# Unread matmuls around the first raw scores, maxima on partitions of their own, and a rotation of three score banks shared with the turned maxima

### Which function is being tuned?

```python
# part one, on x of shape (2, 2048, 256), H = 16 heads of 64
x = x + linear_attention(layernorm(x)) @ Wo
x = layernorm(x0 + x + gelu(layernorm(x) @ Wf1) @ Wf2)
# part two, H = 16 heads, 8 values of query, key and value per head
Q, K, V = x @ q_w + q_b, x @ k_w + k_b, x @ v_w + v_b
scores = einsum('bhsk,bhtk->bhst', Q[..., :8], K) / sqrt(8)
attn = softmax(scores, axis=-1)
ao = einsum('bhst,bhtv->bhsv', attn, V)
# then the output projection, a router with the top 2 of 8 experts, the experts and a last layernorm
```

### Which lines change?

- Raw products contract over 96 partitions instead of 72, and shifted products over 128 instead of 96. The maxima's three rows move from partitions 72 to 74 to partitions 96 to 98; the keys' minus ones and the queries' zeros are set on partitions 64 to 127.
- The shifted scores rotate through three banks for the whole stage, and the turned maxima take a turn in the same rotation (`score_slot`, `turn_slot`, `wait_for_slot`). The bank that the turned maxima had to themselves is gone, and so are the four banks at the end. The spread denominators use half of a raw buffer.
- Unread products: four fp32 ones of 512 columns in the last step of part one ahead of the turning of the normed rows, six of the same shape at the end of part one, one bf16 product after every second raw product from the fourth on in the lead, and four before the first turning of maxima.

```diff
@@ clear_stacks @@
-                    pool.memset(ks[64:ROWS, h, :].bitcast(F32), TWO_MINUS_ONES).then_inc(hand.k_minus, 1)
+                    pool.memset(ks[64:P, h, :].bitcast(F32), TWO_MINUS_ONES).then_inc(hand.k_minus, 1)
-                pool.memset(qs[64:ROWS, :, :].bitcast(F32), 0.0).then_inc(hand.q_clear, 1)
+                pool.memset(qs[64:P, :, :].bitcast(F32), 0.0).then_inc(hand.q_clear, 1)
@@ part one, TensorE @@
-            def keep_busy(n):
-
-                pe.wait_ge(hidden_ready, STEPS * FC)
+            def keep_busy(n, moving, into):
+
                 for _ in range(n):
-                    pe.matmul(A[0][:, :], kw[:, 0, :], feat_own[:, 0, :], start=True, stop=True)
+                    pe.matmul(into[:, :], kw[:, 0, :], moving[:, 0, :], start=True, stop=True)
...
+                if last:
+                    keep_busy(4, feat3, A[1])
                 for c in range(DC):
                     turn_norm(1, g, c, x3)
...
             own_queries_early()
-            keep_busy(3)
+            pe.wait_ge(hidden_ready, STEPS * FC)
+            keep_busy(3, feat_own, A[0])
             turn_last()
             own_queries()
             project(A[0][:, :], lambda c: kw[:, c, :], lambda c: feat3[:, c, :], proj_full)
             last_values()
+            keep_busy(6, feat3, U)
@@ the rotation @@
-TAIL = H * KEY_TILES - LEAD - GROWTH + PARTIALS
+RAMP_FILL, TURN_FILL = 1, 4
+def turned_ahead_of(r):
+
+    quad, i = divmod(r, PARTIALS)
+    grows = quad % 2 and quad // 2 < GROWTH
+    k = quad * PARTIALS + LEAD + min(quad // 2, GROWTH) + (0, 1, 3, 5 if grows else 4)[i]
+    return sum(TG * RAWS * (g + 1) + 2 * after(g) - 1 < k for g in range(GROUPS))
+def score_slot(r):
+
+    return r + turned_ahead_of(r)
+def turn_slot(g):
+
+    return g + sum(turned_ahead_of(r) <= g for r in range(H * KEY_TILES))
...
-        S2 = [ps(f"shifted{i}", [P, 512]) for i in range(2)]
+        S2 = [ps(f"shifted{i}", [P, 512]) for i in range(3)]
         AV = ps("av", [P, 512])
-        SPREAD = ps("spread_den", [P, 512])[0:EARLY, :]
-        TR = SPREAD[0:PARTS * TG * NT, 0:P // 2].bitcast(BF16)
+        SPREAD = S1[1][0:EARLY, 512:1024]
+        def turned_tops(g):
+            return S2[turn_slot(g) % 3][0:PARTS * TG * NT, 0:P // 2].bitcast(BF16)
...
         def score_bank(r):
-            if r < TAIL:
-                return S2[r % 2][:, :]
-            return (S2[0][:, :], S2[1][:, :], S1[1][:, 0:512], S1[1][:, 512:1024])[r % 4]
+            return S2[score_slot(r) % 3][:, :]
@@ softmax stage, TensorE @@
+            def keep_busy(n, rows, h):
+
+                for _ in range(n):
+                    pe.matmul(S2[1][:, :], ks[0:rows, h % KEY_SETS, 0:P], qs[0:rows, h % KEY_SETS, :], start=True, stop=True)
...
-                last = pe.matmul(S1[unit % 2][:, part * 512:(part + 1) * 512], qs[0:STACK, h % KEY_SETS, tile * P:(tile + 1) * P],
-                                 ks[0:STACK, h % KEY_SETS, quarter * 512:(quarter + 1) * 512], start=True, stop=True)
+                last = pe.matmul(S1[unit % 2][:, part * 512:(part + 1) * 512], qs[0:ROWS, h % KEY_SETS, tile * P:(tile + 1) * P],
+                                 ks[0:ROWS, h % KEY_SETS, quarter * 512:(quarter + 1) * 512], start=True, stop=True)
...
+            def wait_for_slot(n):
+
+                for g in range(GROUPS):
+                    if turn_slot(g) == n - 3:
+                        pe.wait_ge(rows_ready, g + 1)
+                for r in range(H * KEY_TILES):
+                    if score_slot(r) == n - 3:
+                        pe.wait_ge(exp_done, r + 1)
+
             def turn_tops(g):
+                if g == 0:
+                    keep_busy(TURN_FILL, ROWS, 0)
                 pe.wait_ge(tops_ready, g + 1)
...
+                wait_for_slot(turn_slot(g))
+                pe.transpose(turned_tops(g), top_parts[:, :, :].rearrange("p i c -> p (i c)"), identb[:, :]).then_inc(tops_turned, 1)
...
-                if r >= TAIL + 4:
-                    pe.wait_ge(exp_done, r - 3)
-                elif r >= TAIL + 2:
-                    pe.wait_ge(raw_taken, H * UNITS)
-                elif r >= 2:
-                    pe.wait_ge(exp_done, r - 1)
-                pe.matmul(score_bank(r), ks[0:ROWS, h % KEY_SETS, c * P:(c + 1) * P], qs[0:ROWS, h % KEY_SETS, :],
+                wait_for_slot(score_slot(r))
+                pe.matmul(score_bank(r), ks[:, h % KEY_SETS, c * P:(c + 1) * P], qs[:, h % KEY_SETS, :],
                           start=True, stop=True).then_inc(shifted_full, 1)
...
             for k in range(LEAD):
                 raw_and_turn(k)
+                if k % 2 and k >= 3:
+                    keep_busy(RAMP_FILL, ROWS, 0)
```

More of the change, by code:

```diff
@@ L1349, in load_shift @@
                 sp.wait_ge(rows_ready, g + 1)
-                sp.dma_start(qs[STACK:STACK + PARTS, g % KEY_SETS, :].rearrange("r (q s) -> r q s", s=P),
+                sp.dma_start(qs[ROWS:ROWS + PARTS, g % KEY_SETS, :].rearrange("r (q s) -> r q s", s=P),
                              top_rows[:, g % 2, :]).then_inc(shift_ld[g % 2], 16)
@@ L1472, in take_rows @@
                     v.wait_ge(shift_ld[g % 2], g // 2 * 16)
-                v.tensor_copy(top_rows[:, g % 2, :], TR[:, :]).then_inc(rows_ready, 1)
+                v.tensor_copy(top_rows[:, g % 2, :], turned_tops(g)).then_inc(rows_ready, 1)
             def early_outputs():
@@ L1565, in raw @@
                     pe.wait_ge(raw_taken, unit - 1)
-                last = pe.matmul(S1[unit % 2][:, part * 512:(part + 1) * 512], qs[0:STACK, h % KEY_SETS, tile * P:(tile + 1) * P],
-                                 ks[0:STACK, h % KEY_SETS, quarter * 512:(quarter + 1) * 512], start=True, stop=True)
+                last = pe.matmul(S1[unit % 2][:, part * 512:(part + 1) * 512], qs[0:ROWS, h % KEY_SETS, tile * P:(tile + 1) * P],
+                                 ks[0:ROWS, h % KEY_SETS, quarter * 512:(quarter + 1) * 512], start=True, stop=True)
                 if part:
                     last.then_inc(raw_full, 1)
+            def wait_for_slot(n):
[5 more added lines that the diff above has]
+                        pe.wait_ge(exp_done, r + 1)
             def turn_tops(g):
+                if g == 0:
+                    keep_busy(TURN_FILL, ROWS, 0)
                 pe.wait_ge(tops_ready, g + 1)
-                if g:
-                    pe.wait_ge(rows_ready, g)
-                else:
+                if g == 0:
                     pe.wait_ge(b_made, 2)
-                pe.transpose(TR[:, :], top_parts[:, :, :].rearrange("p i c -> p (i c)"), identb[:, :]).then_inc(tops_turned, 1)
+                wait_for_slot(turn_slot(g))
+                pe.transpose(turned_tops(g), top_parts[:, :, :].rearrange("p i c -> p (i c)"), identb[:, :]).then_inc(tops_turned, 1)
             def raw_and_turn(k):
@@ L1645, in _ @@
             pe.wait_ge(den_ready, 1)
-            pe.wait_ge(rows_ready, GROUPS)
+            pe.wait_ge(raw_taken, H * UNITS)
             pe.matmul(SPREAD, heads[:, :], den[:, 0, :], start=True, stop=True).then_inc(den_spread, 1)
[L1648 to L1653, removed]
             sum_last(0)
             weigh(H * QUADS - 1)
-            keep_busy(2)
+            pe.wait_ge(exp_done, H * KEY_TILES)
+            keep_busy(2, P, H - 1)
             sum_last(1)
-            keep_busy(4)
+            keep_busy(4, P, H - 1)
             pe.wait_ge(last_ready, LATE_HEADS)
```

### What does the profiler show before the change?

How to read it: one execution, slowest core, us unless ns; L and a number is a source line. 1 busy time by engine, 2 the same in 40 slices (tenths; PEclk the granted TensorE clock), 3 DMA queues, 4 the chain that set the end, 5 groups by cost and what they waited for, 6 DMA issues and landing times. The chain is left out here.

```text
span 836.3 us, 13402 instructions; the slowest of 8 cores (833.4 to 836.3 us)
## 1 busy us (share of the span) xinstructions
PE 792.9 (95%) x5282; PEld 561.4 (67%) x5282; DVE 503.0 (60%) x951; ACT 356.6 (43%) x604; POOL 166.2 (20%) x249
## 2 busy tenths in 40 slices
PE   3899999999999999999999897799999999999997
PEld 2688878898878888889889693122222222279997
DVE  5744564554554654664543557768888888376555
ACT  1731144611263512263422221267777777742121
POOL 2452020003020000010300001047888000200001
PEclk9999999999999999999999999599999999999999
DMA  7410000004010000010000011233443111200000
GB/s 192 132 52 27 1 30 23 1 2 9 2 63 20 1 1 2 13 45 1 29 2 1 1 46 55 75 117 89 134 144 92 28 40 26 54 1 1 1 1 26
DMA packets 20733, 32.98 MB, mean 39 GB/s; under 512 B 7633, under 2 KB 13993, under 8 KB 20417
## 3 DMA queue, kind: packets, MB, share of 16 engines
q0 software_dynamic: 4832, 16.46, 7.4%
q1 hardware_dynamic: 14399, 15.31, 6.6%
q10 hardware_dynamic: 1440, 0.36, 0.3%
HBM read 27.43 MB, written 4.57 MB: 38 GB/s over the span
## 5 line engine op out<-in xcount | busy, mean ns | idle before, releaser
L1459 DVE TENSOR_REDUCE tops<-raw 128x1 f32<-128x1024 f32 x128 | 151.8, 1219 | 35.2 <-PE raw L1566 35.1
L1543 ACT ACTIVATE pt<-shifted 128x512 f32<-128x512 f32 x242 | 133.0, 598 | 45.1 <-PE shifted L1596 44.0
L1566 PE MATMUL raw<-ks,qs 72*128 72x512 bf16 x256 | 94.2, 411 | 11.4 <-DVE tops L1459 4.8
L1596 PE MATMUL shifted<-qs,ks 96*128 96x512 bf16 x242 | 93.8, 394 | 0.6 <-ACT pt L1543 0.5
L1596 PEld LDWEIGHTS shifted<-qs,ks 96*128 96x128 bf16 x242 | 23.1, 98 | 94.5 <-ACT pt L1543 71.4
L971 PE MATMUL num_den<-vt,work 128*128 128x65 f32 x512 | 70.6, 262 | 0.0
L1607 PE MATMUL av<-pt,v_all 128*9 128x512 f32 x512 | 67.8, 602 | 0.1
L971 PEld LDWEIGHTS num_den<-vt,work 128*128 128x128 f32 x512 | 67.0, 191 | 0.2
L857 PE MATMUL upd<-wo,work 128*128 128x256 f32 x256 | 58.1, 380 | 0.8 <-ACT work L778 0.8
L857 PEld LDWEIGHTS upd<-wo,work 128*128 128x128 f32 x256 | 47.6, 190 | 8.3 <-issue 1.4
L901 PE MATMUL acc<-wv,feat_parts 128*128 128x512 f32 x192 | 52.5, 409 | 0.0
(11 more groups left out here) (243 smaller groups left out, 1376.8 us busy)
## 6 DMA issues: line engine op xcount, KB each, us to landing
w_in<-in_L_ffn_w POOLq DMA_DIRECT2D x16, 512.0 KB, 5.2
ks<-k_parts SPq DMA_DIRECT2D x12, 288.0 KB
x<-in_x POOLq DMA_DIRECT2D x4, 512.0 KB, 4.5
x<-in_L_attn_Wf POOLq DMA_DIRECT2D x4, 512.0 KB, 4.2
x_norm<-in_x POOLq DMA_DIRECT2D x3, 512.0 KB, 5.2
k_parts<-parts SPq DMA_DIRECT2D x12, 128.0 KB, 2.4
qs<-q_parts SPq DMA_DIRECT2D x15, 72.0 KB
kT<-in_L_attn_Wk SPq DMA_DIRECT2D x1, 1024.0 KB, 10.8
```

Source lines behind the costliest of these rows:

```text
L1459: v.tensor_reduce(tops[:, g % 2, tile, half:half + 1], S1[u % 2][:, :], axis=AX.X, op=ALU.max)\
L1543: s.activation(pt[:, r % (2 * PARTIALS), :], score_bank(r), ACT.Exp, scale=KPH ** -0.5).then_inc(exp_done, 1)
L1566: last = pe.matmul(S1[unit % 2][:, part * 512:(part + 1) * 512], qs[0:STACK, h % KEY_SETS, tile * P:(tile + 1) * P], ks[0:STACK, h % KEY_S ...
L1596: pe.matmul(score_bank(r), ks[0:ROWS, h % KEY_SETS, c * P:(c + 1) * P], qs[0:ROWS, h % KEY_SETS, :], start=True, stop=True).then_inc(shift ...
```

### How fast was the old version?

| what | value |
|---|---|
| median of 3 runs | 839.01 us (838.96 to 840.67) |
| the profiled execution's own time | 838.08 us |
| span of its slowest core (core 2) | 836.3 us; all cores 833.4 to 836.3 |
| TensorE (PE) busy | 792.9 us, 95% of the span |
| VectorE (DVE) busy | 503.0 us, 60% |
| ScalarE (ACT) busy | 356.6 us, 43% |
| raw products (L1566) | 256, 94.2 us, 411 ns each |
| shifted products (L1596) | 242 recorded, 93.8 us, 394 ns each |
| maxima (L1459) | 128, 151.8 us, 1219 ns each |
| exponentials (L1543) | 242 recorded, 133.0 us, 598 ns each |
| mean granted TensorE clock, all cores | 0.978 to 0.983 |

### What happened to the run time?

Run time stayed within half a per cent, down by 0.28%.

The changed kernel takes 837.86 us (median of 20 runs, 836.29 at the least) where the kernel before takes 840.74 in the same series. The ratio is 0.9972, 95% interval 0.9965 to 0.998: faster by 2.4 us of 839.01, about half of the 4.8 us forecast. The profiled execution took 837.49 us, its slowest core (core 1) spans 835.7 us.

What follows compares the result with a forecast made beforehand. TensorE was taken to set the pace around the change, at half clock for 26 us. Terms +0.3 - 5.3 - 0.9 + 0.9 - 1 + 1 = -5.0 gave 834.0 us; predicted 834.2, between 831.5 and 840.2.

Steps and rivals of the forecast that it cites:

- the end with three banks: End of the softmax stage, where ScalarE is busy 16.40 of 17.24 us: three banks instead of four cost about +1 us.
- the start of the stage: Between the parts: six unread fp32 products, 5.2 us in all, overhang the wait by about 1 us; counted as +0.3.
- the quads: First three quads of shifted products behind the lead: 13.75 us, about 8.5 at full clock; -5.3 us if the clock holds.
- The clock falls in the empty wait between the two parts: TensorE has nothing to run for 4.23 us; the clock then falls to 0.50; six unread products bridge the empty stretch.
- More partitions cost nothing per column.: Raw and shifted products over more partitions: no cost per column, and no term in the sum.
- the raw products wait for a key load anyway: Start of the stage: a key load delays the raw products, so the later start counts only +0.3 us.
- the lead gives back 0.9: Lead of raw products (17.29 us), mostly held by maxima and loads: about -0.9 us if the clock holds.
- My 8.5 us for three quads at full clock: Estimate for the first three quads and their raw products, taken from the next four quads' 11.68 us.
- The four unread products ahead of the normed rows cost 0.9.: Ahead of the turned normed rows: four unread products take 3.4 us in a wait of 2.46, so +0.9 us.
- The third bank gives 1 us in the steady part: Steady part, where the exponentials hold TensorE for 0.5 us in all: the third bank frees little, -1 us.
- The rival that I named: Lead, TensorE only half busy: clock falls anyway, products cost +1.2, the end +1; 840.8 us. Chance of slower: 0.12.

### Why was the prediction right in direction, and wrong in size and cause?

The main cause of the gain is the wider products, not the unread ones. With raw products on 96 partitions instead of 72 and shifted ones on 128 instead of 96, and nothing else changed, the slowest of a die's four cores spans 833.8 us instead of 837.9 (medians; 833.6 to 834.6 against 836.5 to 839.9). That is more than the whole change gained (2.4 us, 0.9972). The rotation of three banks alone cost 3.8 us on the same chip. Both together, without the new unread products, give a ratio of 0.9967 (0.9953 to 0.9981), with them 0.9972 (0.9965 to 0.998); the unread products alone, on the narrow layout, made the kernel slower, 1.002 (1.0005 to 1.0034).

The forecast was 4.8 us less and the measured gain 2.4. The step that failed in the mechanism is the second below, the wider products counted as nothing. The terms that made the size wrong are the end with three banks (+3.1 instead of +1), the start of the stage (+1.4 instead of +0.3) and the quads (-3.95 instead of -5.3).

1. **The clock falls in the empty wait between the two parts, and the quads behind the lead pay for it; unread products in the wait keep it.** The first half is right: the clock at 0.50 lasted 27.3 to 34.1 us per core before, and 0 or 6.8 us after; from the first exponential to the thirteenth core 2 took 9.97 us instead of 13.08. The remedy was not enough: with the unread products alone the wait was filled just the same, and the clock fell at 522 to 525 us for 24 to 31 us.
2. **"More partitions cost nothing per column."** True of the cost, and the step that failed all the same, since I took the wider products for inert. With them alone, the clock that had fallen came back after 17.1 to 23.9 us, where the kernel before took 27.3 to 34.1; with three banks and narrow products it took 30.7 to 34.1 us. The narrow layout with all the unread products had TensorE busy for 10.00 and 9.96 of two times 10 us and the clock still at 0.50. The Trainium skill ("TensorE: Matmul & The Clock Gate", What's actually happening) says that the gate is set "based on how busy the PE has been recently". If busy is read as recorded time, the traces here don't agree: of two cores that entered the stage at the same time, the one with narrow products was the busier (7.77 against 7.36 of 10 us, then 9.96 against 9.14) and had its clock back 10 us later.
3. **The six unread products cost +0.3, since the raw products wait for a key load anyway, and the lead gives back 0.9.** The first of the two is mis-sized. The first raw product came 1.44 us later (11.16 us behind the own query product instead of 9.72). The lead, from the first raw product to the first exponential, got shorter by 1.07 us in the mean (17.38 to 16.31) and took 15.6 us on the cores that kept the clock. So the first exponential comes no earlier than before. At full clock the lead is held by 13 maxima of some 1.2 us each. The key load that I took for the limit held TensorE for 2.0 us on core 2, the core that I read, but on four of eight cores not at all; after the change two cores still wait for it, for 0.6 and 1.2 us.
4. **The quads give back 5.3 us.** Mis-sized: it was 3.1 on core 2, and in the mean 3.95 from the first exponential to the fourth weighing (18.94 to 14.99 us). My 8.5 us for three quads at full clock came from later quads. The first ones carry up to five raw products each, and at full clock TensorE has to wait 1.4 us for their maxima, where before it never did.
5. **The four unread products ahead of the normed rows cost 0.9.** Right: 0.81 (2.42 to 3.23 us), on every core. What I left out is what they save: before, two of eight cores lost 1.1 us to a fall of the clock of 3.4 us at that very place, and none did after.
6. **The third bank gives 1 us in the steady part and costs 1 at the end.** The first half is near (156.44 to 155.04 us: a quad mostly takes 2.82 instead of 2.87), the second is off by a factor of three: the last eight quads took 20.52 us instead of 17.38. With three banks the fourth product of a quad waits for the first exponential of the same quad, which stops ScalarE for 0.31 us in each quad of 2.38. With a fourth bank put back there the kernel was at 0.993 (0.9912 to 0.9948), and these quads at 17.97 us. It is the largest single loss in the change.
7. **The slowest core.** I reckoned with one core. The clock now falls on some cores and not on others, and the slowest of eight is nearly always one with a lower mean clock (835.4 us against 832.9). With twice the unread products in the lead the clock fell there on no core of the profiled execution, and there was no measurable gain, 0.9964 (0.9953 to 0.9975): they lengthened the lead by 0.4 us on the other cores, and small losses elsewhere then set the slowest.

The rival that I named, that the clock falls all the same in the lead, came true on four of eight cores, and for 6.8 us only. Its 840.8 us did not follow from its terms: +1.2 and +1 on 839.0 give 841.2.

On top of the wider products the unread ones net to nothing. Against the kernel with that layout and without them, in the means of one execution each, they give 1.0 us in the lead, 0.6 in the first quads and 0.6 ahead of the own query product, and cost 1.4 at the start of the stage and 0.8 at the normed rows. The sums of all stretches fall by 1.3 us both for the changed kernel (362.52 to 361.21) and for the layout without unread products (361.18), where the timed runs give 2.4 and 2.8. A part of that rest lies in the execution that was profiled: for the kernel before it took 838.08 us, less than any of its 20 timed runs (838.96 at the least), for the changed one 837.49, near its median of 837.86. What the kernel before loses beyond it in its other executions isn't recorded.

### What carries over to other kernels?

When the clock stays low although TensorE looks busy all the time, look at how many partitions each product reads: padding the contraction (72 to 96 and 96 to 128 partitions) cost no time per product here and brought the clock back 9 to 10 us earlier, where unread narrow products made the low stretch some 4 us shorter and cost more than that gave. Try each part of such a change alone: here one part gained 4.1 us and another lost 3.8. Before an unread product goes in, ask what ends the wait at that place; a wait that another engine's work sets anyway gives back nothing, and a product that overhangs it costs its overhang. When a rotation of banks gets one more in the steady part, check the stretch in which the pace changes to another engine: here ScalarE, with four tiles a round, ran without a stop on four banks and not on three.

### What did the runs show of the hardware?

- Two bf16 products of 512 columns start 0.43 us apart at a granted clock of 0.50 and 0.22 us apart at 1.00, on 72, 96 and 128 partitions alike. The Trainium skill ("TensorE: Matmul & The Clock Gate", Back-to-back issue gap) gives N / 1.2 and N / 2.4 + 2.5 ns, that is 427 and 216 ns, and the traces agree on all three numbers of partitions.
- How long the clock stays at 0.50 depends on the partitions that the products read. Two pairs of kernels differ in that alone: 27.3 to 34.1 us with 72 and 96 and 17.1 to 23.9 with 96 and 128 on two and four banks, 30.7 to 34.1 and 20.5 to 23.9 us with the rotation of three. Which of the two products does it wasn't tried apart, nor whether it is the number of partitions or what stands in them.
- TensorE recorded busy for 20 us on end (10.00 and 9.96 of 10 us) kept a clock of 0.50 throughout, with raw and unread products on 72 partitions and shifted ones on 96. With raw and unread products on 96 and TensorE busy for 8.60 and 8.75 of 10 us it kept 1.00.
- With the rotation of three banks and narrow products the clock fell behind the softmax stage on two of six cores, for 10.2 and 13.7 us. With wide products and the same rotation it was 3.4 us at the most: on three of eight cores without the new unread products, on none in the changed kernel.
